# Who makes the high parts of the next expert's weights in the dense expert layers

**Profiler page.** The page is one execution under the profiler, slowest core; times in us unless marked ns, Lnnn a source line. Parts: engine busy times, 40 slices in busy tenths (PEclk is TensorE's granted clock), DMA queues, the critical chain, the costliest instruction groups (busy, mean ns, idle before and its releaser), DMA issues. The chain is left out here.

```text
span 2205.1 us, 31698 instructions
## 1 busy us (share of the span) xinstructions
PE 1862.3 (84%) x10028; PEld 1224.4 (56%) x10028; DVE 1537.5 (70%) x2917; ACT 1205.3 (55%) x2148; POOL 987.8 (45%) x1672
## 2 busy tenths in 40 slices
PE   5999999996899889996799975599689999996470
PEld 4655555554788544443677753478566565554360
DVE  4777777775677766663688764599967777775752
ACT  3666666663788745553455552355566666662330
POOL 4466666663333223333333000133447777774435
PEclk8999999998899879995899987699899999998585
DMA  4033333222221100000311000134203333333252
GB/s 156 8 30 29 30 29 29 28 26 35 87 68 58 36 1 1 1 1 26 128 39 39 1 1 3 64 128 154 75 8 32 34 32 35 31 33 47 121 153 63
DMA packets 105882, 104.87 MB, mean 48 GB/s; under 512 B 20593, under 2 KB 88132, under 8 KB 105094
## 3 DMA queue, kind: packets, MB, share of 16 engines
q1 hardware_dynamic: 102406, 94.69, 21.6%
q0 software_dynamic: 3328, 8.33, 1.2%
HBM read 74.44 MB, written 11.80 MB: 39 GB/s over the span
## 5 line engine op out<-in xcount | busy, mean ns | idle before, releaser
L695 ACT ACTIVATE probs_t<-p_ps 128x512 f32<-128x512 f32 (+3 forms) x512 | 258.3, 517 | 214.1 <-PE p_ps L571 197.8
L761 DVE TENSOR_REDUCE neg_max<-s_ps 128x1 fp32r<-128x512 f32 (+3 forms) x512 | 296.3, 579 | 70.6 <-PE s_ps L554 43.9
L585 PE MATMUL o_ps<-probs_t,v 128*64 128x512 f32 (+3 forms) x1024 | 234.3, 537 | 2.3 <-POOL probs_t L447 2.2
L567 PE MATMUL p_ps<-q_parts,k_parts_a 128*128 128x512 f32 (+3 forms) x512 | 216.2, 422 | 0.0
L91 PE MATMUL up_ps<-h_high_e,w_high_e 128*128 128x512 f32 x488 | 200.8, 411 | 12.5 <-DVE product_e L2086 6.3
L1444 POOL TENSOR_TENSOR w_high_e<-w_slot_e,zeros 128x256 fp32r<-128x256 f32 (+1 forms) x110 | 84.5, 787 | 276.7 <-PE up_ps L93 174.4
L92 PE MATMUL up_ps<-h_low_e,w_high_e 128*128 128x512 f32 x488 | 196.5, 403 | 0.0
L93 PE MATMUL up_ps<-h_high_e,w_low_e 128*128 128x512 f32 x488 | 195.4, 400 | 0.0
L551 PE MATMUL s_ps<-k_parts_a,q_parts 128*128 128x512 f32 (+3 forms) x512 | 184.4, 360 | 11.9 <-DVE z_inverse L775 11.6
L571 PE MATMUL p_ps<-q_parts_b,k_parts_b 128*128 128x512 f32 (+3 forms) x512 | 186.2, 364 | 4.9 <-DVE q_parts_b L768 4.6
L567 PEld LDWEIGHTS p_ps<-q_parts,k_parts_a 128*128 128x128 f32 x512 | 97.3, 190 | 167.1 <-issue 87.4
(11 more groups left out here) (394 smaller groups left out, 4566.2 us busy)
## 6 DMA issues: line engine op xcount, KB each, us to landing
g_slot_e<-g_rows SPq DMA_DIRECT2D x66, 512.0 KB, 3.9
h_feat<-z_inverse SPq DMA_DIRECT2D x512, 32.0 KB, 2.8
slots_in<-zeros SPq DMA_DIRECT2D x16, 256.0 KB, 4.2
wq_slot<-l_wq SPq DMA_DIRECT2D x64, 64.0 KB, 2.3
wk_slot<-l_wk SPq DMA_DIRECT2D x64, 64.0 KB, 2.0
w_slot_e<-l_w SPq DMA_DIRECT2D x16, 256.0 KB, 4.2
sl_w<-l_w SPq DMA_DIRECT2D x4, 1024.0 KB, 9.8
se_xb<-slots_in SPq DMA_DIRECT2D x16, 256.0 KB, 4.3
```

The lines of the kernel that those rows point to most:

```text
L567: pe.matmul(into, k_a[:, j % 4, i * P:(i + 1) * P], q_st[:, j % QR, seen(i)], start=True, stop=False)
L585: mm = pe.matmul(o_ps[half(h), g % 2, seen(c)], core.v[:, batch(g) * Q + c, f:f + DV], pt[:, j % 4, c, seen(c)], start=c == 0, stop=c == Q ...
L695: act.activation(pt[:, j % 4, i, seen(i)], p_ps[:, i % 2, seen(i)], ACT.Exp).then_inc(probs.sem, 1)
L761: dve.tensor_reduce(nm[:, j % 2, i:i + 1], s_ps[:, i % 2, 0:keys(i)], AX_X, ALU.max, negate=True)\
```

**Starting point.**

- median of 3 runs: 2214.0 us (2213.34 to 2216.58)
- the profiled execution, its own time: 2206.95 us
- its span: 2205.1 us
- busy over the span: PE, DVE, ACT, POOL: 1862.3, 1537.5, 1205.3, 987.8 us

**Computes.**

```python
# layer 0: 8 experts, D 128, F 512
h = silu(x @ W1[e] + b1[e]);  y += g[:, e] * (h @ W2[e] + b2[e])
...
# layer 1: 8 experts, F 448, gated (the kernel joins them to 4 pairs of 896)
h1 = einsum('th,efh->tef', x, w1); h3 = einsum('th,efh->tef', x, w3)
y = einsum('tef,ehf->th', silu(h1) * h3 * g[:, :, None], w2)
...
# layer 2: 15 experts and a shared one of twice the width (17 in all), F 128, gated
h = einsum('td,efd->etf', xt, fc1_w) + fc1_b[:, None, :]
xh, g = h[..., :F], h[..., F:]
a = gelu(g) * xh * geglu_mult[:, None, :]
y = einsum('etd,te->td', einsum('etf,edf->etd', a, fc2_w) + fc2_b[:, None, :], comb)
```

**Change tried.** In all three layers GpSimd no longer makes the high parts of the weights (except for the first expert); it waits for them and makes the low parts. ScalarE makes the high parts between its activations. In layers 0 and 1 it makes those of expert e + 1 in window e, in pieces of at most 512 columns, one after each unit from unit 6 on (layer 0: two pieces, layer 1: six). In layer 2 it makes w1 of expert e + 1 after unit 2 of window e, and w2 of expert e itself after unit 1 of window e. SyncE, TensorE and VectorE have the same instructions as before.

```diff
@@ -1448,6 +1448,18 @@
             last = pool.tensor_tensor(low[:, c], full[:, c], high[:, c].bitcast(F32), ALU.subtract)
         last.then_inc(made_low.sem, 1)
 
+    def low(self, pool, high, low, full, made_low):
+        for c in range(0, full.shape[1], 2 * P):
+            c = slice(c, min(c + 2 * P, full.shape[1]))
+            last = pool.tensor_tensor(low[:, c], full[:, c], high[:, c].bitcast(F32), ALU.subtract)
+        last.then_inc(made_low.sem, 1)
+
+    def low_w1(self, pool, s):
+        self.low(pool, self.w1_hi[s][:], self.w1_lo[s][:], self.w1_s[s][:], self.w1_split)
+
+    def low_w2(self, pool, s):
+        self.low(pool, self.w2_hi[s][:], self.w2_lo[s][:], self.w2_s[s][:], self.w2_split)
+
     def split_w1(self, pool, e, s):
         self.split(pool, self.w1_hi[s][:], self.w1_lo[s][:], self.w1_s[s][:], self.w1_high, self.w1_split, e)
 
@@ -1477,6 +1489,8 @@
     MIXED = FB // 2 if G == 2 else FB
     SUMS = G * B
     DELAY = LAG + 2
+    pieces = lambda n: [slice(k, k + n // -(-n // S)) for k in range(0, n, n // -(-n // S))]
+    W1_PIECES, W2_PIECES = pieces(weights.w1.shape[2]), pieces(weights.w2.shape[2])
     BIAS = FB * parts
     (h_high, h_split, up_full, activated, product_made, a_high, a_made, down_done, y_scaled, y_turned) = (
         signal(core, n) for n in (
@@ -1565,12 +1579,10 @@
                 def window(e, s, first=False, last=False):
                     if not first:
                         pool.wait_ge(*weights.slot[s](16 * loads * (e // 2 + 1)))
-                        if old(e, 2):
-                            pool.wait_ge(*up_full((e - 1) * U))
-                        weights.split_w1(pool, e, s)
-                        if old(e, 2):
-                            pool.wait_ge(*down_done((e - 1) * U))
-                        weights.split_w2(pool, e, s)
+                        pool.wait_ge(*weights.w1_high(1 + e * len(W1_PIECES)))
+                        weights.low_w1(pool, s)
+                        pool.wait_ge(*weights.w2_high(1 + e * len(W2_PIECES)))
+                        weights.low_w2(pool, s)
 
                 pool.wait_ge(*ln.xn_dve(B))
                 router.constants(pool, core.g[:, 0:1, :])
@@ -1688,8 +1700,24 @@
                            .then_inc(activated.sem, 1)
                         if not (first and u < 1):
                             high(n - 1, (u - 1) % U)
+                        if not last and u >= LAG + 2:
+                            high_of_next_weights(e, s, u - LAG - 2)
                     if last:
                         high(e * U + U - 1, U - 1)
+
+                def high_of_next_weights(e, s, k):
+                    if k == 0:
+                        act.wait_ge(*weights.slot[1 - s](16 * loads * ((e + 1) // 2 + 1)))
+                    if k < len(W1_PIECES):
+                        if k == 0 and old(e, 1):
+                            act.wait_ge(*up_full(e * U))
+                        act.copy(w1_hi[1 - s][:, W1_PIECES[k]], weights.w1_s[1 - s][:, W1_PIECES[k]])\
+                           .then_inc(weights.w1_high.sem, 1)
+                    elif k < len(W1_PIECES) + len(W2_PIECES):
+                        if k == len(W1_PIECES) and old(e, 1):
+                            act.wait_ge(*down_done(e * U))
+                        part = W2_PIECES[k - len(W1_PIECES)]
+                        act.copy(w2_hi[1 - s][:, part], weights.w2_s[1 - s][:, part]).then_inc(weights.w2_high.sem, 1)
 
                 def high_of_h(b):
                     act.wait_ge(*ln.done(b + 1))
@@ -1808,8 +1836,8 @@
                     dve.tensor_tensor(xb, xb, token_bank(b).rearrange("p (q d) -> p q d", q=Q), ALU.add)
     units, sums = E * U, E * SUMS
     stage_ends(core, h_high=B, h_split=B, up_full=units, activated=units, product_made=units if glu else 0,
-               a_high=units, a_made=units, down_done=units, y_scaled=B, y_turned=B, w1_high=E, w1_split=E,
-               w2_high=E, w2_split=E, sum_cleared=1, y_weighed=sums, y_summed=sums,
+               a_high=units, a_made=units, down_done=units, y_scaled=B, y_turned=B,
+               w1_high=1 + (E - 1) * len(W1_PIECES), w1_split=E, w2_high=1 + (E - 1) * len(W2_PIECES), w2_split=E, sum_cleared=1, y_weighed=sums, y_summed=sums,
                weights_slot0=16 * loads * ((E + 1) // 2), weights_slot1=16 * loads * (E // 2),
                biases_slot0=16 * ((E + 1) // 2) if b1 is not None else 0,
                biases_slot1=16 * (E // 2) if b1 is not None else 0,
@@ -1925,11 +1953,10 @@
                 def window(e, s, first=False, last=False):
                     if not first:
                         pool.wait_ge(*weights.slot[s](16 * loads * (e // 2 + 1)))
-                        pool.wait_ge(*up_full((e - 1) * U if old(e, 2) else R + 1))
-                        weights.split_w1(pool, e, s)
-                        if old(e, 2):
-                            pool.wait_ge(*down_done((e - 1) * U))
-                        weights.split_w2(pool, e, s)
+                        pool.wait_ge(*weights.w1_high(e + 1))
+                        weights.low_w1(pool, s)
+                        pool.wait_ge(*weights.w2_high(e + 1))
+                        weights.low_w2(pool, s)
 
                 pool.wait_ge(*ln.xn_dve(B))
                 router.constants(pool, core.g[:, choices:E, :] if choices < E else core.g[:, 0:1, :])
@@ -2036,6 +2063,15 @@
                            .then_inc(activated.sem, 1)
                         if not (first and u < ahead):
                             high(n - ahead, (u - ahead) % U)
+                        if u == 1 and not first:
+                            if old(e, 2):
+                                act.wait_ge(*down_done((e - 1) * U))
+                            act.copy(w2_hi[s][:], weights.w2_s[s][:]).then_inc(weights.w2_high.sem, 1)
+                        if u == 2 and not last:
+                            act.wait_ge(*weights.slot[1 - s](16 * loads * ((e + 1) // 2 + 1)))
+                            if old(e, 1):
+                                act.wait_ge(*up_full(e * U))
+                            act.copy(w1_hi[1 - s][:], weights.w1_s[1 - s][:]).then_inc(weights.w1_high.sem, 1)
                     if last:
                         for u in range(U - ahead, U):
                             high(e * U + u, u)
```

**After the run.** Slower: a run takes 0.52% more time than it did.

The changed kernel takes 2226.35 us (median of 6 runs, 2219.72 to 2230.12) against 2213.24 us for the kernel before on the same chip (2213.11 to 2216.58). The measured ratio is 1.0052, with a 95% interval of 1.0037 to 1.0066 (the two medians divided give 1.0059, which lies inside it): slower, by some 8 to 15 us. The profiled execution took 2226.57 us, its span is 2223.8 us.

The account below looks back on a forecast made before the run. TensorE, never pausing in mid-stage, was taken as the bound. In layer 2 a loop of 8.8 us against 8.35 adds 0.45 us for some 14 experts, or 6 us, taking 2214 us to 2220 us; range 2212 to 2227 us.

Parts of the forecast that it names:

- layers 0 and 1 would neither gain nor lose: Layers 0 and 1: ScalarE has room for two or six copies of about 0.6 us; 0 us, up to 1 us in layer 0.
- layer 2 would lose, through the loop over the biases: Layer 2: the later w2 split delays the next expert's token weights and biases, closing a loop; 0.45 us an expert, 6 us.
- The way to the other side: Layer 2: biases land 2.1 us after their issue, loop under 8 us and hidden, 2214 us; within 0.2% had chance 0.36.
- The size of the loop, 8.8 us: Layer 2: from one expert's first activation until the next expert's biases land, 8.8 us against TensorE's 8.35 us.
- The landing: Layer 2, end of the loop: token weights land 3.8 us after their issue, the biases queued right behind them hardly sooner.
- the predicted excess of 0.45 us an expert: Layer 2: loop of 8.8 us against 8.35 us of TensorE work, for some 14 experts, or 6 us.
- its term in the loop: Layer 2: ScalarE's new copy of 128 columns, about 0.35 us, estimated from 0.61 us for 512 columns.

**Why the prediction was right in direction, and too small.**

**Main cause.** The change made the kernel slower, 2226.35 us against 2213.24 us (ratio 1.0052), because in layer 2 the low part of w2 now comes after ScalarE's unit 1, and SyncE, which issues in order, holds the next expert's biases behind the wait for it. They were issued 5.6 us after a window's first activation, not 2.5, and the next first activation, which needs them, followed 3.4 to 4.35 us later. That closes a loop from one expert's first activation to the next one's: 9.30 us on average over 14 windows, where TensorE's work alone takes 8.35 us. The 0.95 us more, 14 times, are 13.3 us, which is the growth of the stage from 151.3 to 164.6 us. With the biases issued ahead of the weights and nothing else moved, the window fell to 8.71 us; with w1 made two units earlier besides, and every other part of the change kept, it was 8.35 us again and the kernel took 2213.88 us, against 2215.66 us for the kernel before on the same chip and 2213.49 us for the kernel before with its biases first.

**That layers 0 and 1 would neither gain nor lose: right.** With the change in these two layers alone the kernel took 2216.77 us against 2215.68 us (ratio 0.9998, 0.9988 to 1.0008). TensorE was busy for 100.00 of 100 us and 130.00 of 130 us there, before and after, so GpSimd's copies had been hidden, and ScalarE, busy for 89 of the 100 us in layer 0 with them, had room.

**That layer 2 would lose, through the loop over the biases: right.** With the change in layer 2 alone the ratio was 1.0056. With w1 made earlier, but the biases left where they were, the window stayed long (9.47 us), with ScalarE waiting for biases in 12 of its windows. The way to the other side, that the biases would land 2.1 us after their own issue because they don't queue behind the token weights, didn't come about: they took 3.7 us. They are 1.5 KB, and were issued 0.6 us after a transfer of 512 KB on the same queue; before, 1.8 us lay between the two.

The Trainium skill, "DMA: Bandwidth & Descriptors", section "Queues, rings and completion order", says that each DMA engine takes the descriptors of an issuer's ring in order, and that a semaphore's write lands only after that engine's earlier writes. The trace agrees: 2.1 us became 3.7 us when the issue moved closer to the large transfer, and issued ahead of the weights they took 1.6 us.

**The size of the loop, 8.8 us, against 9.30 on average: the step that failed.** The sum was 2.3 to the end of the weighting, 0.61 for the high part, 0.35 for the copy, 0.46 for the low part, 1.28 to the issue of the token weights, and 3.8 for these to land. In the window from 1470.07 to 1479.22 us the same terms were 2.22, 0.73, 0.19, 0.55, 1.34 and 4.12. All but the last differ by 0.16 us or less and sum to 5.03 against 5.00. In eleven windows in a row that part was 4.96 to 5.03 us, so the sum was right up to there, with its errors cancelling. The landing was mis-sized: from the issue of the token weights to the next first activation it was 4.4 us on average and not 3.8. The 3.8 us was the median of the token weights before; the biases, issued 0.6 us after them, landed later and not with them, and in the changed kernel even the token weights took 4.4 us. Why these took 0.6 us longer, and why the last term went from 3.9 to 4.9 us between windows, no run here separates. In the window of 9.89 us it was 4.93 us from the issue of the token weights at 1520.95 to the activation at 1525.88. So the predicted excess of 0.45 us an expert was really 0.95, the 6 us were 13, and the time of 2226.35 us lies just within the range's upper end of 2227 us; the mechanism was right, but that the number fell inside is in part luck. An excess is a difference of two nearly equal sums: an error of 0.5 us in 9 doubled it.

**A second late hand-over was missed.** The low part of the next w1 is also made later, after unit 2. From the activation at 1473.47 us that is 0.69 for it, 0.62 for the high part, 0.40 for the copy and 0.74 for the low part, which ends at 1476.16 us, while TensorE was through with its work at 1475.74 + 0.23 us. In the changed kernel this added nothing of its own, since the loop was longer anyway: with w1 made two units earlier and the biases left, the window was no shorter (9.47 us). With only the biases issued first it showed, as 0.36 us a window on average (8.71 us against 8.35). It showed in nine windows of fourteen, those in which this low part took 1.19 to 1.27 us; where it took 0.74 or 0.75 us, the window was 8.3 to 8.5 us.

**That ScalarE's added work costs nothing beyond its term in the loop: right.** The prediction gave it 0.35 us there; from the end of the high part to that of the copy it was 0.19. A late release alone, with no copies on ScalarE, made the kernel before slower (2246.77 us, 10.78 us a window); and all the copies, with both hand-overs early, cost nothing in a steady window.

**What to carry to other kernels.**

An engine that issues in order passes its lateness on to everything behind the wait. When a step moves to another engine, look for who waits on its completion and what else stands behind that wait in the same queue; here a transfer of 1.5 KB was worth 13 us. Before reckoning what work on an idle engine saves, ask when its result is released: GpSimd's copies were free, and what counted was that it released them at the start of a window. And when a fix returns the total to where it was, look at the windows all the same: here a gain of 5 us at the start hid a loss of 5 us later on.

**What the runs showed of the hardware.**

GpSimd's low part of 128x256 took 0.74 us in thirteen windows of the changed kernel and 1.07 us in those of the kernel before; with the biases issued first it took 0.74 or 0.75 us in five windows, the five that were 8.3 to 8.5 us long, and 1.19 to 1.27 us in nine, the nine that were 8.8 to 9.1. In one of the nine VectorE's weighting had begun at 1451.50, and the low part, begun at 1451.59, took 1.25 us. In the other direction VectorE's weighting took 0.74 us alone and 1.21 us when it met GpSimd's low part at 1475.42 us. The Trainium skill, "SBUF — State Buffer", section "SBUF: two separate sides", says that GpSimd and VectorE hold one port pair in turn, for a whole instruction, where VectorE has two inputs in SBUF and GpSimd reads there; the trace agrees, with 0.47 us added to the weighting. Taking the high parts away from GpSimd gave TensorE nothing, as TensorE had not been waiting for VectorE.

A pause of TensorE costs more than its gap: the first matmul after one began 0.33 us ahead of the next (1476.30 to 1476.63 us), where 0.23 us is the rule. With two pauses a window this is 0.2 us of the 0.8 us by which the window of 9.15 us was longer than one of 8.35.

A stretch that the change doesn't touch, from the last expert of layer 0 to the first of layer 1, took 316.8 to 328.5 us in nine profiles. In the slice from 865 to 905 us the granted clock was 1.00 in one profile and 0.83 in another. A difference of 7 us between two single traces can thus be no effect at all; the stage that the change touches has to be compared by itself.
